# Query and key projections of an attention kernel: four batches in a 512-column pass in place of two in a 256-column pass

## What was changed

The h of four batches lies side by side in a buffer of 512 columns, with two such buffers, and is made nine batches ahead of the step and no longer five. From step 11 to step 118 a step computes one 128-row chunk of the queries of four batches in bank_a (12 matmuls of 512 columns), and of their keys in bank_b (12 more). The first 16 batches and the last 4 keep their pairs: steps 11 and 12 hold a pair's part and a quad's, and the last four batches' eight parts, each of 24 matmuls of 256 columns, are done in steps 119 to 124. Saved queries and keys lie in cells by chunk and batch; in every second group of four, chunks 0 to 2 are saved in two copies each, as their cells are apart. The ring of sixteen is gone: x rows are held in four slots for the statistics, and loaded a second time for the residual, by a DMA that ScalarE starts in each step. The body of the loop has eight steps, and stores are started ahead of the block moves.

```diff
-BODY = 4
-LEAD = 8
-AHEAD = 5
+BODY = 8
+SLOTS = 4
+QUADS_FROM = 16
+LATE = 124
 WARMING = (12, 8)
 FINISH = 3
 TURNED_LATE = 2
-RING = 4
...
+def last_h(n):
+
+    return n + 5 + min(4, max(0, (n - 1) // 2))
+
+
+def h_made(t):
+
+    if t.number is None:
+        return [t + 9]
+    return [Batch(0, n) for n in range(last_h(t.number - 1) + 1, last_h(t.number) + 1)]
+
+
+def h_measured(t):
+
+    return h_made(t + 3)
...
+        xs = sb("xs", [P, SLOTS, D])
+        rows = sb("rows", [P, 2, D])
+        adjs = sb("adjs", [P, SLOTS, N])
         adj2 = sb("adj2", [P, 2, N])
         stats = sb("stats", [P, 2, 6])
...
-        h_lo = [sb(f"h_lo{i}", [P, KC, PAIR], F32R) for i in range(2)]
-
-        qk = sb("qk", [P, 2, KC, 2, PAIR])
-        vs = sb("vs", [P, BODY, D])
+        xTs = sb("xTs", [P, SLOTS, KC, N])
+
+        h_hi = [sb(f"h_hi{i}", [P, KC, QUAD], F32R) for i in range(2)]
+        h_lo = [sb(f"h_lo{i}", [P, KC, QUAD], F32R) for i in range(2)]
+
+        qk = sb("qk", [P, CELLS, 2, N])
+        vs = sb("vs", [P, SLOTS, D])
         a = sb("a", [P, HEADS, N])
...
-        spare_a, spare_pr = (xs[:, i, :, :].rearrange("p s d -> p (s d)").rearrange("p (h n) -> p h n", h=HEADS)
-                             for i in range(2))
-        spare_prT = qk[:, 0, :, :, :].rearrange("p c i n -> p (c i n)").rearrange("p (i h q) -> p i h q", i=Q, h=HEADS)
-        spare_o = [t[0][:, 0:KC // 2, :].rearrange("p c n -> p (c n)").rearrange("p (c n) -> p c n", c=KC)
-                   for t in (h_hi, h_lo)]
+        spare_a = xTs[:].rearrange("p s c n -> p (s c n)").rearrange("p (h n) -> p h n", h=HEADS)
+        spare_pr = blocks[0][:].rearrange("p j h q -> p (j h q)").rearrange("p (h n) -> p h n", h=HEADS)
+        spare_prT = qk[:, 0:2 * KC, :, :].rearrange("p b i n -> p (b i n)").rearrange("p (i h q) -> p i h q", i=Q, h=HEADS)
+        spare_o = [h_lo[0][:, i, :].rearrange("p (c n) -> p c n", c=KC) for i in range(2)]
+
+        def cell(b, c):
+
+
+            first = sum(2 * KC - 1 - k for k in range(c))
+            beside = b.early or b.quad_parity == 1
+            if b.slot > c and not beside:
+                return first + b.slot - c - 1
+            return first + KC - 1 - c + b.slot
+
+        def qk_cells(b, c, count):
+
+            return qk[:, cell(b, c):cell(b, c) + count, :, :]
+
+        def residual_rows(u):
+            return xs[:, u.slot, :] if u.late else rows[:, u.parity, :]
...
+        def qk_of_step(t):
+
+
+            if t.number is None or 11 <= t.number < LATE - 5:
+                b = t + 5
+                return [(b.of_quad, b.slot, i, (bank_a, bank_b)[i], t.count(2, i - 21)) for i in range(2)]
+            units = {LATE - 5: [(0, 0)], LATE - 4: [(0, 1)], LATE - 3: [(0, 2), (2, 0)], LATE - 2: [(0, 3), (2, 1)],
+                     LATE - 1: [(2, 2)], LATE: [(2, 3)]}
+            done = sum(len(units[n]) for n in units if n < t.number)
+            return [(Batch(0, LATE + s), c, None, (bank_a, bank_b)[k], 2 * (LATE - 5 - 11) + done + k + 1)
+                    for k, (s, c) in enumerate(units.get(t.number, []))]
+
...
-            def load_x(b, halves=range(RING)):
-                sp.dma_start(xs[:, halves[b.ahead % RING], b.pair, :],
-                             x_of[b.group, :, b.pair, :]).then_inc(x_in[b.pair_parity], 16)
+            def load_x(b):
+
+
+                if (b - 3).within(B):
+                    if b.number is not None and b.number - 4 < SLOTS:
+                        sp.wait_ge(h_normed, (b - 3).count(1, 1))
+                    else:
+                        sp.wait_ge(stats_done, (b - 3).count(1, 1))
+                sp.dma_start(xs[:, b.slots, :], x_of[b.group, :, b.pair, :]).then_inc(x_in[b.pair_place], 16)
...
+            def step(t):
+                ramp = t.number is not None and 0 <= t.number < 12
+                for q in pairs_measured(t):
+                    if q.within(B):
+                        store_row_stats(q)
+                if ramp:
+                    for b in pairs_loaded(t):
+                        load_x(b)
+                    for q in pairs_turned(t):
+                        sp.wait_ge(hT_low, (q - 3).count(1, 1))
+                        load_xT(q)
+                        load_spread(q)
+                if (t - 3).within(B):
+                    store(t - 3)
                 if t.within(B):
                     move_blocks(t)
...
-                if odd and (t + 3).within(B) and b.within(B):
+                if t.parity and (t + 3).within(B) and b.within(B):
                     if (t + 2).within(B):
 
                         sp.wait_ge(adj_doubled, (t + 2).count(1, 1))
                     load_adj(b)
...
+            def qk_quad(b, c, i, bank):
+                hi, lo = h_hi[b.quad_parity], h_lo[b.quad_parity]
+                cols = slice(P * c, P * c + P)
+                return product3(bank[:], lambda k: w_hi[i][:, k, cols], lambda k: w_lo[i][:, k, cols],
+                                lambda k: hi[:, k, :], lambda k: lo[:, k, :])
...
+                    if n == 0 and i is not None:
+                        pe.wait_ge(hT_low, b.count(1, SLOTS))
+                    if (t + 3).early:
+
+                        pe.wait_ge(pair_saved, (t + 3).count(2, n + 1))
+                    elif n == 0:
+
+                        pe.wait_ge(y_done, t.count(1, -2))
+                    elif i is not None:
+
+                        pe.wait_ge(qk_saved, t.count(2, -22))
+                    else:
+
+                        pe.wait_ge(qk_saved, number - 2)
+                    last = qk_quad(b, c, i, bank) if i is not None else qk_pair(b, c, bank)
+                    last.then_inc(qk_ready, 1)
                 u = t - 2
                 if u.within(B):
                     if not (u - 1).within(B):
...
 
-                    pe.wait_ge(qk_saved, (t + 3).count(2, 1))
+                    if units:
+                        pe.wait_ge(qk_saved, units[0][-1])
+                    else:
+                        pe.wait_ge(pair_saved, (t + 3).count(2, 1))
                     output_rows(u)
...
+            def save_unit(b, c, i, bank, number):
+
+                act.wait_ge(qk_ready, number)
+                if i is None:
+                    nc.scalar.copy(qk_cells(b, c, 2).rearrange("p b i n -> p i b n"),
+                                   bank[:].rearrange("p (i b n) -> p i b n", i=2, b=2)).then_inc(qk_saved, 1)
+                elif cell(b + 3, c) == cell(b, c) + 3:
+                    nc.scalar.copy(qk_cells(b, c, SLOTS)[:, :, i, :],
+                                   bank[:].rearrange("p (b n) -> p b n", b=SLOTS)).then_inc(qk_saved, 1)
+                else:
+                    rows_c = bank[:].rearrange("p (b n) -> p b n", b=SLOTS)
+                    nc.scalar.copy(qk_cells(b, c, c + 1)[:, :, i, :], rows_c[:, 0:c + 1, :])
+                    nc.scalar.copy(qk_cells(b + (c + 1), c, KC - 1 - c)[:, :, i, :],
+                                   rows_c[:, c + 1:SLOTS, :]).then_inc(qk_saved, 1)
+
+            def load_rows(u):
+
+                if (u - 2).within(B):
+                    act.wait_ge(out_done[(u - 2).place], (u - 2).pairs_in)
+                act.dma_start(rows[:, u.parity, :], x_of[u.group, :, u.place, :]).then_inc(rows_in[u.parity], 16)
...
                     exponentials(b, (0, 1))
+                units = qk_of_step(t)
+                u = t - 2
+                if u.within(B) and not u.late:
+                    load_rows(u)
                 b = t + 3
-                if b.within(B):
+                if b.early:
                     save_qk(b, 0, bank_a)
-                if (t + 1).within(B) and (t + AHEAD).within(B):
-                    high_hT(t + AHEAD)
+                elif units:
+                    save_unit(*units[0])
+                for b in h_made(t):
+                    if b.within(B):
+                        high_hT(b)
                 b = t + 1
                 if b.within(B):
                     exponentials(b, (2,))
                 b = t + 3
-                if b.within(B):
+                if b.early:
                     save_qk(b, 1, bank_b)
+                    for unit in units:
+                        save_unit(*unit)
+                elif len(units) > 1:
+                    save_unit(*units[1])
 
...
-                    dve.wait_ge(stats_done, b.count(1, 1))
+                for b in measured:
+                    statistics(b)
+
+                if measured:
+                    dve.wait_ge(stats_done, measured[-1].count(1, 1))
                 if (t - 3).within(B):
-                    residual(t - 3, halves)
-                if b.within(B):
+                    residual(t - 3)
+                for b in measured:
                     aggregate(b)
                 if t.within(B):
                     reciprocals(t, 1)
```

More of the change, by code:

```diff
@@ L50, in parity, with number @@
     @property
+    def number(self):
+        return BODY * self.base + self.offset if isinstance(self.base, int) else None
```

(243 more changed lines are left out.)

87 lines of the change are left out of this document (43 added, 44 removed).

## What the kernel has to compute

```
h   = max(layernorm(x), 0)
q, k, v = h @ Wq.T, h @ Wk.T, h @ Wv.T        # 16 heads of 32
a   = q @ k.T * scale + 2 * adj               # per head, 128 x 128
a   = -inf in rows that are all zero;  p = softmax(a), NaN -> 0
out = x + (p @ v, heads joined) @ Wo.T
```

## Baseline

| | |
|---|---|
| Time, median of 3 runs | 1764.33 us (1764.15 to 1767.49) |
| The profiled execution: time, span | 1766.06 us, 1764.1 us |
| TensorE matmul busy | 1752.0 us, 99% |
| TensorE weight load busy (overlaps) | 1539.9 us, 87% |
| VectorE busy | 1456.2 us, 83% |
| ScalarE busy | 1293.4 us, 73% |
| GpSimd busy | 926.0 us, 52% |
| DMA queue: share of 16 engines' span, MB | 52.7%, 260.86 MB |
| TensorE's share of the chain that ended last | 97% |
| Idle time of the scores' matmuls (ahead of them, in all) | 1.8 us |
| Idle time of the transposed output's matmuls | 2.8 us |

### Its profile

The page is one execution under the profiler, slowest core; times in us unless marked ns, Lnnn a source line. Parts: engine busy times, 40 slices in busy tenths (PEclk is TensorE's granted clock), DMA queues, the critical chain, the costliest instruction groups (busy, mean ns, idle before and its releaser), DMA issues.

```text
span 1764.1 us, 55518 instructions
## 1 busy us (share of the span) xinstructions
PE 1752.0 (99%) x17508; PEld 1539.9 (87%) x17508; DVE 1456.2 (83%) x5774; ACT 1293.4 (73%) x5264; POOL 926.0 (52%) x1028
## 2 busy tenths in 40 slices
PE   9999999999999999999999999999999999999998
PEld 8888888888888888888888888888888888888886
DVE  7988888888888888888888888888888888888876
ACT  6877777777777777777777777777777777777776
POOL 4655555555555555555555555555555555555532
PEclk9999999999999999999999999999999999999999
DMA  6455555555555555555555555555555555555532
GB/s 202 129 162 163 146 154 154 145 150 146 156 151 141 155 155 144 150 146 157 151 141 155 156 143 150 147 156 150 142 155 156 142 151 146 157 150 143 144 98 87
DMA packets 198146, 261.48 MB, mean 148 GB/s; under 512 B 55376, under 2 KB 76112, under 8 KB 198096
## 3 DMA queue, kind: packets, MB, share of 16 engines
q1 hardware_dynamic: 198096, 260.86, 52.7%
HBM read 94.90 MB, written 33.68 MB: 73 GB/s over the span
## 4 chain that ended last, share of the span: by engine, by line
PE 97%; ACT 1%; DVE 1%; SPq 1%; DMA 0%; issue 0%; POOL 0%; DVEq 0%; ACTq 0%
PE bank_a L366 13%; PE bank_a L367 13%; PE bank_a L368 13%; PE bank_c L366 8%; PE quad L381 8%; PE bank_o L415 7%; PE bank_b L368 7%; PE bank_b L366 7%; PE bank_b L367 7%; PE bank_c L367 7%; PE bank_c L368 7%; SPq L290 1%; ACT pr L579 1%; DMA a<-in_L_gnn_Wk 0%; ACT pr L612 0%
## 5 line engine op out<-in xcount | busy, mean ns | idle before, releaser
L985 POOL TENSOR_TENSOR pr<-pr,inv_live 128x512 f32<-128x512 f32 x381 | 457.1, 1214 | 779.7 <-DVE inv_live L787 779.5
L579 ACT ACTIVATE pr<-a,negmax 128x128 f32<-128x128 f32 x2032 | 790.4, 396 | 1.6 <-DVE negmax L821 1.6
L821 DVE CUSTOM_DVE_ANT_0 a<-quad,adj 128x128 f32<-128x128 f32 x2032 | 444.4, 284 | 3.0 <-PE quad L381 3.0
L800 DVE STREAM_TRANSPOSE blocks<-pr 128x1024 f32<-128x1024 f32 x252 | 313.5, 1244 | 136.7 <-POOL pr L985 111.4
L579 ACT ACTIVATION_READ_ACCUMULATOR pr<-a,negmax 128x1 f32 x2032 | 394.2, 194 | 0.0
L830 DVE TENSOR_REDUCE absmax<-a 128x8 f32<-128x1024 f32 x254 | 309.3, 1218 | 0.0
L606 ACT CAST o_hi<-bank_o 128x512 fp32r<-128x512 f32 x126 | 74.1, 588 | 290.2 <-PE bank_o L415 290.2
L366 PE MATMUL bank_c<-w_hi_v,h_hi 128*128 128x512 f32 x512 | 215.8, 422 | 0.0
L367 PE MATMUL bank_c<-w_lo_v,h_hi 128*128 128x512 f32 x512 | 202.4, 395 | 0.0
L368 PE MATMUL bank_c<-w_hi_v,h_lo 128*128 128x512 f32 x512 | 201.7, 394 | 0.0
L366 PE MATMUL bank_a<-w_hi_o,o_hi 128*128 128x512 f32 x500 | 198.4, 397 | 0.0
(11 more groups left out here) (118 smaller groups left out, 4357.5 us busy)
## 6 DMA issues: line engine op xcount, KB each, us to landing
prT<-blocks SPq DMA_DIRECT2D x2016, 64.0 KB, 2.0
xs<-in_x SPq DMA_DIRECT2D x64, 512.0 KB, 3.8
out<-xs SPq DMA_DIRECT2D x127, 256.0 KB, 2.2
xTs<-in_xT SPq DMA_DIRECT2D x62, 512.0 KB, 3.7
spread<-row_stats SPq DMA_DIRECT2D x62, 256.0 KB, 4.5
adjs<-in_adj SPq DMA_DIRECT2D x64, 128.0 KB, 3.4
pr<-in_L_gnn_Wq SPq DMA_DIRECT2D x4, 256.0 KB, 5.7
a<-in_L_gnn_Wk SPq DMA_DIRECT2D x4, 256.0 KB, 6.0
```

The costliest lines, as they stand in the source:

```text
L579: last = nc.scalar.activation(probs_of(b)[:, i, :], scores_of(b)[:, i, :], ACT.Exp, bias=negmax[:, b.parity, i:i + 1], scale=-1.0, accum_o ...
L800: nc.vector.transpose(blocks[b.parity][:, :, heads, :].rearrange("p j h q -> p h j q"), pr[:, heads, :].rearrange("p h (j m) -> p h j m", ...
L821: last = nc.vector.tensor_tensor_reduce(out=scores_of(b)[:, i, :], in0=quad[r][:, c, :], in1=adj2[:, b.parity, :], scale=-SCALE, scalar=3. ...
L985: nc.gpsimd.tensor_tensor(probs_of(b)[:, heads, :], probs_of(b)[:, heads, :], inv_live[:, b.parity, heads].unsqueeze(2).to_broadcast([P, K ...
```

## On the chip

Run time went up by 2.4%.

The changed kernel takes 1810.9 us (median of 4 runs, 1808.06 to 1813.44), against 1765.91 us for the kernel before (4 runs, 1764.15 to 1777.39): the ratio is 1.0238, 95% interval 1.021 to 1.0266. It is slower, where 1755 us was forecast. The profiled execution took 1808.06 us, with a span of 1805.9 us.

A forecast was written before the change was run, and what follows sets the result against it. TensorE was taken to bound the kernel where the change acts; 13 us gained in the passes, less 3 for the tail and 1 for the ramp, gave 9 us: 1755 us, with 8 chances in 10 between 1746 and 1767.

The forecast's parts named there:

- the passes: Queries and keys, steps 11 to 118: 24 512-column matmuls replacing 48 of 256 save about 0.12 us a step, some 13 us.
- the tail: Four of steps 119 to 124: matmul falls to 10.7 us, below VectorE's 11.2; TensorE waits 2 to 4 us in all.
- the ramp: Start of the kernel, fuller with h made nine batches ahead: may cost another 1 us.
- TensorE bounds these steps: Where the change acts: TensorE busy for all 680.00 us between 220 and 900 us, VectorE 566.52, ScalarE 500.51.
- the second load of x: Loading x again, like the work of VectorE and GpSimd, lies beside the path; no cost in the sum.
- The way to the other side: ScalarE 1.6 us later before copying bank_a: output rows wait 0.25 us a step, about 1782 us; slower by over 0.2%: 0.13.

## Review

### Why the prediction was wrong

**The main cause of the slowdown is the length of the loop's body, which the prediction put at nothing without a reason.** Its sum had terms for the passes, the tail and the ramp, and none for the loop. The change doubled the body from four steps to eight, to fix the places of two groups of four batches in the code. With four steps the engines keep their loop: in the trace of before no code is fetched between 188 and 1604 us, and every step takes 13.57 us, at the jumps back too. With eight, code is fetched all through, and at each of the eleven jumps back VectorE stops for 2.3 to 4.4 us, ScalarE for 2.0 to 3.5 and TensorE for 0.4 to 2.9, with nothing from the other engines to wait for. A jump makes two steps together 2.1 to 4.9 us longer. That is 34.8 us of the 41.8 us between the two spans. Both directions were shown: the old kernel with nothing but an eight-step body went to 1835.75 us (it took 1770.21 beside it), and the changed kernel with its loop written out went from 1810.9 to 1774.05 us. Fetching alone is not the cost: the old kernel with its loop written out fetches code all through as well, and took 1766.73 us.

The Trainium skill ("Runtime: NRT & Kernel Launch", section "Instruction fetch mechanics") says that code is prefetched in sequence only, and that a taken branch whose target is not in the current window of two pages forces a fetch of that page before execution goes on. The traces agree that a jump to code that is not held costs time and straight code does not: 2.1 to 4.9 us at a back edge in the changed kernel, and 13.57 us a step in the old kernel written out. They do not settle how much is held. The section also gives TensorE room for 2048 instructions; by an estimate from the records, 8 steps of 112 matmuls and 112 weight loads are 1792, and would fit. The measurement decides: code was fetched again in every pass, 109 fetches of 16 KB between 220 and 1600 us.

**The gain of the passes was less than half of what was forecast.** The prediction gave 0.12 us a step to 24 passes of 512 columns in place of 48 of 256. The timeline of TensorE in the changed kernel, one step:

```profile
904.49 0.39 PE L499 MATMUL bank_c<-w_lo_v,h_hi 128*128 128x512 f32 x1
...
907.05 0.39 PE L498 MATMUL bank_a<-h_hi,w_hi_q 128*128 128x512 f32 x1
...
912.67 0.39 PE L498 MATMUL bank_a<-w_hi_o,o_hi 128*128 128x512 f32 x1
...
915.24 0.39 PE L500 MATMUL bank_a<-w_hi_o,o_lo 128*128 128x512 f32 x1
```

The queries and keys take 5.62 us (907.05 to 912.67) and took 5.69: a gain of 0.07, at the low end of the 0.07 to 0.17 that the prediction had. The output rows right behind them went the other way, from 2.53 to 2.57 us (912.67 to 915.24) over eleven distances. The step fell by 0.047 us, from 13.567 to 13.520, and the 106 steps between batches 14 and 120 gave 4.9 us, not 13. The direction was right and the term was mis-sized. Why a pass of 512 columns costs 0.234 us here, and 0.230 in the output rows before, was not tried.

**The tail was mis-sized too.** The prediction saw that four steps near the end lose half of their queries and keys, and would fall from 13.5 only to VectorE's 11.2 us. They fell to 12.47 us. It named VectorE as what would hold them; it was ScalarE's copy of bank_a. These steps write their one part into bank_a, and the output rows, which need the bank again, follow at once. In the timeline of one such step of the changed kernel:

```profile
1698.65 0.57 ACT L761 COPY qk<-bank_a 128x512 f32<-128x512 f32 x1
...
1699.36 0.47 PE L498 MATMUL bank_a<-w_hi_o,o_hi 128*128 128x512 f32 x1 [1.48 <-ACT qk L761]
```

The copy stands in ScalarE's order behind eight exponentials, and TensorE waits 1.48 us for it, in each of the four steps. The keys' part into bank_b used to cover that time. Steps 11 and 12, with both a pair's and a quad's part, cost 11.3 us more than before, and the end gave back only 4.1: 7.2 us where 3 were forecast.

**The ramp was mis-sized.** It cost 4.1 us up to the scores of batch 12 and not 1 (3.8 us between the two kernels with their loops written out). One piece can be seen: at 103.25 us VectorE has waited 3.94 us for x, and TensorE then waits 1.34 us for the residual that frees bank_a. The rest was not taken apart.

**What held:** TensorE bounds these steps, and the second load of x, the row loads that ScalarE starts and the copies in two parts cost the steps in the middle no wait of TensorE. With the loop written out they stay at 13.52 us while DMA engines are busy for 66% of the time and not 54%. The way to the other side that the prediction named, ScalarE's copy of bank_a coming late in all 108 steps, did not come about in them: TensorE waits for that copy in the four steps of the tail, 5.9 us in all, and once in the ramp, 1.3 us.

Without the loop's body, the forecast sum of -9 us would have been -4.9 in the passes, +7.2 for the work of steps 11 and 12 that the end does not give back, and +4.1 for the ramp: about +6 us. The two kernels with their loops written out, 1774.05 and 1766.73 us, lie 7.3 us apart. The change would not have paid even with the back edges taken away.

### What to carry to other kernels

Read the body of a loop as a size: before a change unrolls it further, see in the trace whether code is fetched inside the loop, and take the back edge as a cost once it is. Where none is fetched yet, as here, run the old kernel with the longer body alone. When a pipeline's lead grows, count the work that moves into the ramp and how much of it the end can give back; an end bound by a copy or another engine gives back less. Half as many passes over the same columns saved 0.07 us in 24 matmuls here, so such a change has to be free in everything else.

### What the hardware showed that was not expected

- A loop goes from no fetch at all (four steps, 188 to 1604 us) to fetches in every pass (eight steps). In the two kernels with their loops written out in full, one packet of the instruction queue q8 goes with 254 and 253 matmuls and weight loads (35016 by 138 in the old one, 29832 by 118 in the changed one), so q8, by this estimate, brings TensorE's code. Four steps of the old kernel, 1088 matmuls and weight loads, are then 4.3 packets, and were held; eight steps of the changed one, 1792, are 7.1, and nine packets came in every pass. Whether TensorE's code or that of another engine was too long was not separated.
- Part of a back edge is paid in the clock. In the old kernel with the long body TensorE sat idle for 2.59 and then 1.82 us, and was granted 0.81 on average over the 18.4 us that followed the start of the step, between its levels of 1.2 and 2.4 GHz, and 1.00 from then on. In the changed kernel, behind an idle time of 2.92 us, the granted clock was 0.89 over the next step, and at another back edge, with gaps of 1.00 and 1.15 us, it stayed at 1.00.
- A back edge cost 3.2 us in the changed kernel (34.8 us at eleven) and 6.1 us in the old one with a long body (66.9 us at eleven), and most of the difference is the clock. The clock records of the traces have TensorE at its lower level for 10.2 us behind three of the back edges in the changed kernel, and for 61.4 us behind all eleven in the old one. By an estimate half of that time is lost, 5.1 and 30.7 us, beside 25.3 and 35.0 us of idle time. Why the clock fell behind some back edges and not others is not shown: it fell after waits of 2.92, 2.51 and 2.12 us in the changed kernel, and not after one of 2.29.
- The same amount of code fetched in a straight line costs nothing that shows: 138 fetches of 16 KB with all steps at 13.57 us.
